# Layer 1 of a two-layer cross-attention block: when a head's output is copied out of PSUM, and the order of a block's first transposes

### Which function is being tuned?

```python
q = rmsnorm((h @ Wq.T).reshape(b, 256, 32, 128).transpose(0, 2, 1, 3), q_norm_w)
k = rmsnorm(repeat((ctx @ Wk.T).reshape(b, 1601, 8, 128).transpose(0, 2, 1, 3), 4), k_norm_w)
v = repeat((ctx @ Wv.T).reshape(b, 1601, 8, 128).transpose(0, 2, 1, 3), 4)
probs = softmax(einsum('bhqd,bhkd->bhqk', q, k) / sqrt(128) + mask)
out = einsum('bhqk,bhkd->bhqd', probs, v)
return out.transpose(0, 2, 1, 3).reshape(b, 256, 4096) @ Wo.T
```

### Which lines change?

A head that ends with step 7j-1 is copied out (ScalarE) and its low half made (VectorE) in step 7j+1 in place of step 7j, so behind that step's own high and low halves. At a block's start the transposes of steps 0 and 1 are ordered by query half: TensorE waits for the exp of the first half, makes four transposes, waits for that of the second half, and makes the other four; before, it waited for both first.

```diff
--- before.py
+++ after.py
@@ -207,6 +207,7 @@
         SCORE_AT = (-3, -2, 0, 1)
         MAX_AT = (-2, -1, 1, 2)
         EXP_AT = (1, 4)
+        HEAD_STEP = 1
         OUT_STEPS = {2: 0, 5: 1}
         ADD_STEPS = {3: 0, 6: 1}
 
@@ -296,7 +297,7 @@
 
             def heads_done(self, s):
 
-                if s % STEPS == 0 and s // STEPS - 1 >= self.first_out:
+                if s % STEPS == HEAD_STEP and s // STEPS - 1 >= self.first_out:
                     yield s // STEPS - 1
 
 
@@ -1430,13 +1431,18 @@
                         pe.wait_ge(act_p, (u0_ + j) * QT + QT)
                     ring_free(("T", s))
                     for i in range(min(2, TT - 2 * k)):
-                        t = 2 * k + i
-                        n = keys_in(t)
                         for q in range(QT):
-                            c = i * S + q * P
-                            ins = pe.transpose(ps[0:n, plan.bank(("T", s)), c:c + P],
-                                               probs[:, j % 2, q, t * P:t * P + n], ident)
+                            ins = transpose_p(s, i, q)
                     ins.then_inc(pe_pT, 1)
+
+                def transpose_p(s, i, q):
+
+                    j, k = divmod(s, STEPS)
+                    t = 2 * k + i
+                    n = keys_in(t)
+                    c = i * S + q * P
+                    return pe.transpose(ps[0:n, plan.bank(("T", s)), c:c + P],
+                                        probs[:, j % 2, q, t * P:t * P + n], ident)
 
                 def values(j, k):
                     u = u0_ + j
@@ -1477,8 +1483,15 @@
                         between(-1)
                 for j, i in plan.others(-1, SCORE_AT):
                     scores(j, *QUARTERS[i])
-                for s in range(AHEAD):
-                    transposes(s)
+                for q in range(QT):
+                    pe.wait_ge(act_p, u0_ * QT + q + 1)
+                    for s in range(AHEAD):
+                        if q == 0:
+                            ring_free(("T", s))
+                        for i in range(2):
+                            ins = transpose_p(s, i, q)
+                        if q == QT - 1:
+                            ins.then_inc(pe_pT, 1)
                 for s in range(BLOCK_STEPS):
                     if plan.exists(("T", s + AHEAD)):
                         transposes(s + AHEAD)
```

### What did one profiled run look like?

The page is one execution under the profiler, slowest core; times in us unless marked ns, Lnnn a source line. Parts: engine busy times, 40 slices in busy tenths (PEclk is TensorE's granted clock), DMA queues, the critical chain, the costliest instruction groups (busy, mean ns, idle before and its releaser), DMA issues. The chain is left out here.

```text
span 3757.6 us, 76922 instructions
## 1 busy us (share of the span) xinstructions
PE 3584.6 (95%) x24448; PEld 3222.9 (86%) x24448; DVE 2438.8 (65%) x5022; ACT 2161.2 (58%) x5205; POOL 1483.8 (39%) x1940
## 2 busy tenths in 40 slices
PE   7999998899999999999999999999999999988995
PEld 5777775799999999999989999999999999977995
DVE  5666674666666666666666666666666666665555
ACT  4888895455555555555555555555655555544773
POOL 4778797322223232222233222222422222244556
PEclk9999999999999999999999999999999999999998
DMA  9690000210011210100112001001210010125887
GB/s 363 246 325 7 36 1 18 80 34 28 28 32 41 74 40 28 33 28 28 36 51 73 29 28 33 28 28 40 87 33 28 28 33 28 51 90 207 281 281 251
DMA packets 99003, 302.01 MB, mean 80 GB/s; under 512 B 12064, under 2 KB 12064, under 8 KB 98080
## 3 DMA queue, kind: packets, MB, share of 16 engines
q1 hardware_dynamic: 93728, 283.29, 22.3%
q0 software_dynamic: 5120, 16.78, 1.3%
HBM read 233.97 MB, written 100.14 MB: 89 GB/s over the span
## 5 line engine op out<-in xcount | busy, mean ns | idle before, releaser
L1094 PE MATMUL ps<-arena_r 128*128 128x256 f32 (+3 forms) x17364 | 2695.5, 308 | 30.4 <-DVE arena_r L2144 17.1
L1094 PEld LDWEIGHTS ps<-arena_r 128*128 128x128 f32 (+1 forms) x17364 | 2358.0, 188 | 185.6 <-DVE arena_r L2144 25.0
L1743 ACT ACTIVATE arena_r<-ps 128x512 fp32r<-128x512 f32 (+6 forms) x1600 | 732.5, 474 | 672.6 <-PE ps L1437 377.3
L2144 DVE TENSOR_TENSOR arena_r<-ps,arena_r 128x512 fp32r<-128x512 f32 (+4 forms) x1524 | 786.3, 529 | 489.1 <-ACT arena_r L1743 487.3
L2192 DVE CUSTOM_DVE_ANT_0 arena_f<-ps,arena_f 128x801 f32<-128x801 f32 (+1 forms) x512 | 523.1, 1022 | 258.1 <-PE ps L1094 235.8
L840 POOL CAST arena_r<-arena_f 128x512 fp32r<-128x512 f32 x194 | 119.6, 617 | 1108.7 <-PE ps L1094 951.7
L1437 PE MATMUL ps<-arena_f 128*128 128x128 f32 (+1 forms) x3328 | 506.4, 274 | 44.9 <-DVE arena_r L2144 26.4
L1877 ACT ACTIVATE arena_f<-arena_f 128x1601 f32<-128x1601 f32 x256 | 418.0, 1633 | 129.4 <-DVE arena_f L2196 129.2
L1437 PEld LDWEIGHTS ps<-arena_f 128*128 128x128 f32 (+1 forms) x3328 | 379.1, 140 | 65.3 <-DVE arena_r L2144 36.1
L1743 ACT ACTIVATE arena_r<-arena_f 128x512 fp32r<-128x512 f32 (+1 forms) x741 | 383.5, 540 | 53.2 <-DVE arena_f L2696 42.2
L2218 DVE TENSOR_REDUCE arena_f<-ps 128x1 f32<-128x800 f32 (+1 forms) x256 | 252.0, 990 | 156.8 <-PE ps L1174 153.7
(11 more groups left out here) (191 smaller groups left out, 3104.5 us busy)
## 6 DMA issues: line engine op xcount, KB each, us to landing
xs_d<-arena_f SPq DMA_DIRECT2D x33, 1024.0 KB, 13.6
arena_f<-in_wq SPq DMA_DIRECT2D x66, 512.0 KB, 3.6
arena_f<-in_wo SPq DMA_DIRECT2D x64, 512.0 KB, 3.6
spare<-in_ctx_t SPq DMA_DIRECT2D x32, 800.5 KB, 8.0
arena_f<-in_wg SPq DMA_DIRECT2D x32, 512.0 KB, 5.2
arena_f<-in_wd SPq DMA_DIRECT2D x32, 512.0 KB, 3.7
arena_f<-in_wu SPq DMA_DIRECT2D x31, 512.0 KB, 6.1
arena_f<-xs_d SPq DMA_DIRECT2D x31, 512.0 KB, 4.0
```

The costliest lines, as they stand in the source:

```text
L1094: ins = pe.matmul(dst, left[a], right[c], start=start and n == 0, stop=stop and n == len(parts) - 1)
L1743: return act.activation(dst, src, ACT.Copy, **kw)
L2144: return dve.tensor_tensor(dst, src, raw(hi), ALU.subtract)
```

### How fast was the old version?

| | before |
|---|---|
| time, median of 3 | 3760.83 us (3759.17 to 3761.43) |
| time of the profiled execution | 3759.3 us |
| its span | 3757.6 us |
| TensorE (PE) busy | 3584.6 us, 95% |
| VectorE (DVE) busy | 2438.8 us, 65% |
| ScalarE (ACT) busy | 2161.2 us, 58% |
| granted TensorE clock, mean | 0.989 |
| TensorE busy, 2000 to 2200 us (layer 1) | 97.64 and 98.13 of each 100 us |

### What was expected?

TensorE was taken to bound the layer-1 blocks. 32 x (0.47 + 0.5) = 31 us added and 16 removed gave +15 on 3760.8, 3776 us; predicted 3775, 8 in 10 between 3758 and 3788.

### What happened to the run time?

New time over old: 1.0045, so close to no change.

| | before | after |
|---|---|---|
| time, median of 5 | 3760.83 us (3758.4 to 3761.43) | 3778.83 us (3776.7 to 3780.03) |
| ratio, 95% interval | | 1.0045 (1.0034 to 1.0057) |
| time of the profiled execution | 3759.3 us | 3777.79 us |
| its span | 3757.6 us | 3776.0 us |
| granted TensorE clock, mean | 0.989 | 0.986 |

A forecast was written before the change was run, and what follows sets the result against it.

The forecast's parts named there:

- the moved head: Head's low half on VectorE, put behind a 512-column low half of about 0.6 us: TensorE's first value product waits longer, a loss.
- Step 21: Value products there, whose wait already showed as 0.48 us idle: start 0.47 us later in each block.
- Step 7: Value products there, whose wait was hidden behind score products: start about 0.5 us late in each block.
- Step 14: Value products there: some 0.3 us of slack left, so no loss.
- The head's sum: Loss from the later head over all blocks: 32 x (0.47 + 0.5) = 31 us added.
- The block's start: First transposes of each layer-1 block: four fill the second exp's wait, 0.5 us a block, 32 x 0.5 = 16 us off.
- nothing waits for that: At the start of a block, ScalarE gets step 0 earlier; claimed to matter to no other work, no size given.
- The strongest way to the other side: Earlier copies and lows of steps 8 and 22 leave the head's low half no later: 3745 us; faster by over 0.2%: 0.13.

### Why was the prediction right?

The prediction was 3775 us with a range of 3758 to 3788; 3778.83 us were measured. The main cause of the loss: the first value product of a head waits for the low half of the head before it, and VectorE now makes that behind a 512-column low half of its own step. With that move alone (the first transposes left as they were) the kernel took 3784.16 us, 25.3 us more than the kernel before; with the new order of the first transposes alone it took 3751.14 us, 7.8 us less. The sum of the two, +17.5 us, is close to the change's +18.0.

The last three heads of a block begin with steps 7, 14 and 21; there the value products wait for the head before.

- **That the moved head lies on TensorE's path** was right. The listed waits of TensorE's matmuls for a low half were 16.7 us in total, and 34.1 us after. What counts most is VectorE's order: with the new order of the transposes, ScalarE's copy moved back and the low half left in front, the kernel took 3754.99 us, 3.9 us more than with the transposes' part alone; the whole change takes 27.7 us more than that part.
- **Step 21, forecast as a loss of 0.47 us a block**: 0.53 us (1.86 to 2.39 between the transposes around it). The forecast was worked out from the last block of a batch, and there it was 0.46; in the other blocks TensorE had waited less before, 0.39 us in place of 0.48.
- **Step 7, forecast as 0.5 us**: 0.38 us (2.26 to 2.64). The forecast's own figures give less than it says: a low half that ends near 2067.8 us, behind scores that start at 2066.40 and run for 1.05, makes 0.35. In the trace of before the head's low half ended 0.38 us before the values started, so that the extra 0.6 us made them start only 0.28 later; once started late, the six value products took 0.97 us in place of 0.88.
- **Step 14, forecast as no loss**: none (2.30 both times). The head's low half ends 0.66 us before the values start there, where it ended 1.26 before. Moved two steps back, the head cost 2.7 us there.
- **The head's sum, forecast as 31 us**, was 25.3 by the run with it alone. With 0.35 us for step 7 the forecast's own sum would have been 32 x (0.47 + 0.35) = 26.
- **The block's start, forecast as a gain of 0.5 us a block, 16 us**: this term was mis-sized by about two. The stretch that holds it became 0.26 us shorter (30.73 to 30.47), and alone it gave 7.8 us. The step that failed is the clause that the earlier step 0 on ScalarE matters to nobody ("nothing waits for that"): the first value product waits for the low half of step 0, which VectorE makes from ScalarE's copy. Four transposes did fill most of the exp's wait, and the scores of step 0 start 0.44 us earlier against the work ahead of them. The low half of step 0 comes only 0.22 earlier: it starts 0.33 us after the scores where it was 0.11 to 0.12, and the row of scores and values grew from 2.05 to 2.23 us. About 0.2 of the 0.44 us was given back there.

So the forecast's 15 us came out close to 18 with both of its terms too large. That the two errors, 6 and 8 us, partly cancelled was luck.

The strongest way to the other side, that copies and low halves made earlier would leave the head's low half no later, came true only in part: at step 21 ScalarE started 0.28 us and VectorE 0.15 us earlier against the transposes of step 23, but the 512-column low half takes 0.69 us.

### What carries over to other kernels?

Before work is moved back in an engine's order, look for what the busiest engine waits for behind it: here a product that uses the other half of a bank still waits for that bank's reader, and 0.6 us more ahead of the reader cost 0.4 to 0.5 us twice a block. A wait that is split so that part of the work fills it gains only until the next wait behind it (here the low half of the same step), so that one has to be sized too. Two parts in one change are best timed apart: here the one worth keeping (-7.8 us) was hidden by the other (+25.3 us).

### What did the runs show that was not expected?

- TensorE's waits for exp and low halves, as listed, came out 3 us shorter after the change (18.0, 25.7 and 16.7 before; 23.3 and 34.1 after) while the kernel became 18 us longer. The list leaves out idle times of 0.15 us and less (0.4 us in all before, 8.0 after), and part of a late start shows as a longer row of matmuls or transposes (2.07 to 2.44 us at step 7, 1.53 to 1.84 at the block's start).
- With the head two steps back TensorE idled 2.2 to 2.6 us three times a block, and its granted clock fell. Two stretches of that run, before and after the end, at 2079.12, of 2.57 us of idle time (length, busy time of PE, the granted clock, then two columns on DMA):

```profile
...
2066.00:2079.00 13.00, 10.38 (x77) 1.00 0.10 26
2079.00:2083.00 4.00, 3.88 (x20) 0.57 0.11 45
...
```

  The granted clock was 1.00, the higher level (2.4 GHz), and then 0.57 on average, so mostly the lower one (1.2 GHz); the same six matmuls took 1.44 us there, 0.97 in the changed kernel. Waits of about 1 us in the other runs' blocks were not followed by such a fall: their granted clock is 1.00 from 720 to 3340 us. Part of the 298.8 us by which that run is longer than the changed kernel is this: the stretch from the transposes of step 24 to the next block grew from 15.50 to 16.68 us though nothing in it was moved.
